# Cross-attention and mixture kernel: the turns written out, the queries' softmax shared out anew

### Which function is being tuned?

```python
qh = softmax(einsum('bcn,oc->bon', q, Wq) per head of 64, axis=-2) * SCALE
kh = softmax(einsum('bcn,oc->bon', k, Wk) per head, axis=-1)
context = einsum('bhdn,bhen->bhde', kh, vh)
out = einsum('bhde,bhdn->bhen', context, qh)
out = einsum('bcn,oc->bon', out, Wo) + bo
out = out / max(norm(out), 1e-12) * g * sqrt(DIM)
x = x + out
x = x + top2_expert_lora(layernorm(x))
```

### What does the change do?

The loop over the 14 middle turns is unrolled. In the queries' stage VectorE takes the maximum straight from PSUM and subtracts it from PSUM into `ke`; ScalarE's copy is gone, and its exponent carries the scale. The scale S_Q moves into the sum's reciprocal. POOL divides, and makes the low half one pair later. `bo` is scaled once and added in the instructions that scale M.

```diff
-            with eng.Fori(0, B - 2) as i:
-                body(Turn(i, 1), Turn(i, 0), True)
+            for i in range(B - 2):
+                body(Turn(None, i + 1), Turn(None, i), True)
...
-            def q_subtract(a, s):
-                pool.wait_ge(q_max, a.at(8, s + 1))
...
+            def q_low(a, s):
+                pool.wait_ge(qs_hi, a.at(8, s + 1))
+                nc.gpsimd.tensor_tensor(qs[:, s % 2, :, LO, :], ke[:, (s % 4) * 2:(s % 4) * 2 + 2, :],
+                                        qs[:, s % 2, :, HI, :], ALU.subtract).then_inc(qs_lo, 1)
...
-                    for s in range(PAIRS + 1):
-                        if s < PAIRS:
-                            q_subtract(a, s)
+                    for s in range(PAIRS):
+                        q_divide(a, s)
                         if s >= 1:
-                            q_divide(a, s - 1)
+                            q_low(a, s - 1)
                     for p in range(PAIRS + 1):
                         if p < PAIRS:
                             inverse_norm(a, p)
+                        if p == 0:
+                            q_low(a, PAIRS - 1)
...
-            def q_copy(a, s):
...
-                for s in range(PAIRS + 2 if a else 0):
-                    if s < PAIRS:
-                        q_copy(a, s)
-                    if 1 <= s <= PAIRS:
-                        q_exponent(a, s - 1)
-                    if s >= 2:
-                        q_high(a, s - 2)
-                    if s == 2:
+                for s in range(PAIRS if a else 0):
+                    if s == 3:
                         act.wait_ge(bd_f, a.at(1, 1))
                         nc.scalar.activation(bd[:, HI, :], bdf, ACT.Copy).then_inc(bd_hi, 1)
-                    if s == 6:
-                        act.wait_ge(m_bo, a.at(1, 1))
+                    if s == 7:
+                        act.wait_ge(m_read, a.at(4, 4))
                         nc.scalar.activation(mm[:, HI, :, :], mf, ACT.Copy).then_inc(m_hi, 1)
+                    q_exponent(a, s)
+                    if s >= 1:
+                        q_high(a, s - 1)
                 for p in range(PAIRS + 2 if a else 0):
                     if p < PAIRS:
                         sum_squares(a, p)
+                    if p == 0:
+                        q_high(a, PAIRS - 1)
...
-            def q_maximum(a, s):
...
+            def q_subtract(a, s):
+                dve.wait_ge(q_ready, a.at(8, s + 1))
+                b = Q_BANKS[s % 2][0]
+                q = ps[:, b:b + 2, :].rearrange("p t (h d) -> p (t h) d", d=DH)
+                nc.vector.tensor_reduce(qmx[:, s % 4, :], q, X, ALU.max).then_inc(q_max, 1)
+                dve.wait_ge(q_max, a.at(8, s + 1))
+                if s >= 4:
+                    dve.wait_ge(qs_lo, a.at(8, s - 3))
+                nc.vector.tensor_tensor(ke[:, (s % 4) * 2:(s % 4) * 2 + 2, :].rearrange("p t (h d) -> p (t h) d", d=DH),
+                                        q, qmx[:, s % 4, :].unsqueeze(2).to_broadcast([P, 2 * HEADS, DH]),
+                                        ALU.subtract).then_inc(q_sub, 1)
...
-            def q_low(a, s):
...
                 for j in (2 * half, 2 * half + 1):
-                    nc.vector.tensor_scalar(mf[:, j, :], ps[:, M_BANK, (j % 2) * DIM:(j % 2 + 1) * DIM],
-                                            krcp[:, j:j + 1], S_M / S_W, ALU.mult, ALU.mult).then_inc(m_read, 1)
+                    nc.vector.scalar_tensor_tensor(out=mf[:, j, :], in0=ps[:, M_BANK, (j % 2) * DIM:(j % 2 + 1) * DIM],
+                                                   scalar=krcp[:, j:j + 1], in1=bo_b[:, :], op0=ALU.mult,
+                                                   op1=ALU.add).then_inc(m_read, 1)
...
+                elif p == 0:
+                    dve.wait_ge(qs_lo, a.at(8, 7))
...
                     if a and s < PAIRS:
-                        q_maximum(a, s)
+                        q_subtract(a, s)
                     if a and 1 <= s <= PAIRS:
                         q_total(a, s - 1)
-                    if a and s >= 2:
-                        q_low(a, s - 2)
                     if f and 1 <= s <= PAIRS:
                         finish_y(f, s - 1)
...
-                    pe.wait_ge(q_copied, a.at(8, s - 1))
+                    pe.wait_ge(q_sub, a.at(8, s - 1))
```

More of the change, by code:

```diff
@@ L179, in build @@
         kr_done = sem("kr_done")
-        m_ready, m_read, m_bo, m_hi, m_split = sem("m_ready"), sem("m_read"), sem("m_bo"), sem("m_hi"), sem("m_split")
-        q_ready, q_copied, q_max, q_sub = sem("q_ready"), sem("q_copied"), sem("q_max"), sem("q_sub")
+        m_ready, m_read, m_hi, m_split = sem("m_ready"), sem("m_read"), sem("m_hi"), sem("m_split")
+        q_ready, q_max, q_sub = sem("q_ready"), sem("q_max"), sem("q_sub")
         q_exp, q_sum, q_rcp, q_nrm = sem("q_exp"), sem("q_sum"), sem("q_rcp"), sem("q_nrm")
@@ L350, in square @@
                                             ALU.add).then_inc(sq_done, 1)
-            def q_subtract(a, s):
-                pool.wait_ge(q_max, a.at(8, s + 1))
-                e = ke[:, (s % 4) * 2:(s % 4) * 2 + 2, :].rearrange("p t (h d) -> p (t h) d", d=DH)
-                m = qmx[:, s % 4, :].unsqueeze(2).to_broadcast([P, 2 * HEADS, DH])
-                nc.gpsimd.tensor_tensor(e, e, m, ALU.subtract).then_inc(q_sub, 1)
             def q_divide(a, s):
@@ L470, in q_exponent @@
                 two = ke[:, (s % 4) * 2:(s % 4) * 2 + 2, :]
-                nc.scalar.activation(two, two, ACT.Exp).then_inc(q_exp, 1)
+                nc.scalar.activation(two, two, ACT.Exp, scale=1.0 / (S_Z * S_W)).then_inc(q_exp, 1)
             def q_high(a, s):
@@ L476, in q_high @@
                     act.wait_ge(q_in[s % 2], a.at(64, 16 * (s // 2)))
-                nc.scalar.activation(qs[:, s % 2, :, HI, :], ke[:, (s % 4) * 2:(s % 4) * 2 + 2, :], ACT.Copy,
-                                     scale=S_Q).then_inc(qs_hi, 1)
+                nc.scalar.activation(qs[:, s % 2, :, HI, :], ke[:, (s % 4) * 2:(s % 4) * 2 + 2, :],
+                                     ACT.Copy).then_inc(qs_hi, 1)
             def sum_squares(a, p):
@@ L727, in q_total @@
                                      X).then_inc(q_sum, 1)
-                dve.wait_ge(q_sum, a.at(8, s + 1))
+                dve.wait_ge(q_sum, a.at(16, 2 * s + 1))
+                nc.vector.tensor_scalar(qsum[:, s % 4, :], qsum[:, s % 4, :], 1.0 / S_Q, None, ALU.mult).then_inc(q_sum, 1)
+                dve.wait_ge(q_sum, a.at(16, 2 * s + 2))
                 nc.vector.reciprocal(qrcp[:, s % 4, :], qsum[:, s % 4, :]).then_inc(q_rcp, 1)
-            def q_low(a, s):
-                dve.wait_ge(qs_hi, a.at(8, s + 1))
-                low(qs[:, s % 2, :, LO, :], ke[:, (s % 4) * 2:(s % 4) * 2 + 2, :], S_Q,
-                    qs[:, s % 2, :, HI, :]).then_inc(qs_lo, 1)
             def finish_y(f, s):
@@ L743, in m_rows @@
             def m_rows(a, half):
-                dve.wait_ge(kr_done, a.at(1, 1))
+                dve.wait_ge(kr_done, a.at(2, 2))
                 dve.wait_ge(m_ready, a.at(2, half + 1))
                 for j in (2 * half, 2 * half + 1):
-                    nc.vector.tensor_scalar(mf[:, j, :], ps[:, M_BANK, (j % 2) * DIM:(j % 2 + 1) * DIM],
-                                            krcp[:, j:j + 1], S_M / S_W, ALU.mult, ALU.mult).then_inc(m_read, 1)
+                    nc.vector.scalar_tensor_tensor(out=mf[:, j, :], in0=ps[:, M_BANK, (j % 2) * DIM:(j % 2 + 1) * DIM],
+                                                   scalar=krcp[:, j:j + 1], in1=bo_b[:, :], op0=ALU.mult,
+                                                   op1=ALU.add).then_inc(m_read, 1)
             def floor_norm(a, p):
@@ L783, in body @@
                     nc.vector.reciprocal(krcp[:, :], ksum[:, :]).then_inc(kr_done, 1)
+                    dve.wait_ge(kr_done, a.at(2, 1))
+                    nc.vector.tensor_scalar(krcp[:, :], krcp[:, :], S_M / S_W, None, ALU.mult).then_inc(kr_done, 1)
                 if f:
@@ L788, in body @@
                     nc.vector.tensor_scalar(g_b[:, :], g_b[:, :], DIM**0.5 * OS, None, ALU.mult).then_inc(g_done, 1)
-                    dve.wait_ge(g_done, 1)
+                    nc.vector.tensor_scalar(bo_b[:, :], bo_b[:, :], S_M, None, ALU.mult).then_inc(g_done, 1)
+                    dve.wait_ge(g_done, 2)
                 for o in range(CC if a else 0):
@@ L804, in body @@
                             hwt[:, HI, :, t * P:(t + 1) * P]).then_inc(ht_done, 1)
-                for s in range(PAIRS + 2):
+                for s in range(PAIRS + 1):
                     if a and s == 2:
@@ L818, in body @@
                         m_rows(a, s - 5)
[L819 to L823, removed]
                     if a and s == 7:
@@ L866, in k_pair @@
                     pe.wait_ge(ctx_split, a.at(2, 2))
-                    pe.wait_ge(q_copied, f.at(8, 8))
+                    pe.wait_ge(q_sub, f.at(8, 8))
                 elif p == 0:
@@ L985, in o_pair @@
```

(2 more changed lines are left out.)

### What does the profiler show before the change?

One profiled execution on the slowest core, in us unless ns is written; L12 is line 12 of the kernel. 1 busy time (PEld: TensorE's weight loads), 2 busy tenths in 40 slices (PEclk: granted clock), 3 DMA queues, 4 the chain that ended last, 5 costly groups with the idle time before them and its releaser, 6 DMA issues.

```text
span 2483.5 us, 43668 instructions
## 1 busy us (share of the span) xinstructions
PE 2203.8 (89%) x17264; PEld 1492.5 (60%) x17264; DVE 1724.5 (69%) x2599; ACT 1129.7 (45%) x1521; POOL 1158.3 (47%) x802
## 2 busy tenths in 40 slices
PE   5689899898998989899898998989989898998986
PEld 2456657576564756657566565765647566575764
DVE  5677858577685776757677685776757767576762
ACT  5445444444444444454454544444444444444430
POOL 0263644616355252654626446163553626446263
PEclk8899999999999999999899999999999999999998
DMA  9356664746756566565746656566565756656450
GB/s 290 97 127 137 136 120 111 145 102 136 136 121 135 109 149 128 124 123 118 148 109 136 122 116 139 106 148 120 127 128 111 157 124 132 120 115 150 74 126 35
DMA packets 695685, 315.72 MB, mean 127 GB/s; under 512 B 668880, under 2 KB 669264, under 8 KB 687184
## 3 DMA queue, kind: packets, MB, share of 16 engines
q1 hardware_dynamic: 695504, 312.86, 58.5%
HBM read 111.48 MB, written 33.55 MB: 58 GB/s over the span
## 4 chain that ended last, share of the span: by engine, by line
PE 62%; DVE 22%; issue 5%; DMA 4%; ACT 3%; POOL 2%; SPq 1%; POOLq 0%; DVEq 0%; ACTq 0%
PE ps L857 16%; PE ps L858 16%; PE ps L859 16%; DVE kx L587 6%; PE ps L905 4%; PE ps L901 4%; PE ps L902 4%; DVE qmx L719 4%; DMA kq<-kx 4%; DVE qsum L725 4%; DVE x2t L739 1%; DVE ct_m L826 1%; ACT ke L465 1%; DVE ct_m L816 1%; SPq L252 1%
## 5 line engine op out<-in xcount | busy, mean ns | idle before, releaser
L356 POOL TENSOR_TENSOR ke<-ke,qmx 128x1024 f32<-128x1024 f32 x128 | 243.6, 1903 | 511.1 <-DVE qmx L719 511.1
L587 DVE SCALAR_TENSOR_TENSOR kx<-ke,kx 128x1024 f16<-128x1024 f32 (+1 forms) x192 | 369.9, 1927 | 86.5 <-DMA kq<-kx 42.7
L857 PE MATMUL ps<-ct_m,kq 128*128 128x256 f16 x1024 | 295.2, 288 | 83.0 <-DVE ke L760 83.0
L362 POOL TENSOR_TENSOR ke<-ke,qrcp 128x1024 f32<-128x1024 f32 x128 | 337.7, 2639 | 5.0 <-DVE qrcp L729 5.0
L857 PE MATMUL ps<-kq,ct_m 128*128 128x128 f16 (+1 forms) x1536 | 315.2, 238 | 21.4 <-ACT ke L440 13.9
L857 PE MATMUL ps<-xh,wb 128*128 128x256 f16 x1024 | 280.5, 274 | 59.3 <-DVE x2t L739 56.3
L858 PE MATMUL ps<-kq,ct_m 128*128 128x128 f16 (+1 forms) x1536 | 315.2, 238 | 0.0
L859 PE MATMUL ps<-kq,ct_m 128*128 128x128 f16 (+1 forms) x1536 | 314.3, 238 | 0.0
L465 ACT ACTIVATE ke<-ps 128x1024 f32<-128x1024 f32 x128 | 131.0, 1024 | 373.2 <-PE ps L859 373.2
L858 PE MATMUL ps<-ct_m,kq 128*128 128x256 f16 x1024 | 295.3, 288 | 0.0
L859 PE MATMUL ps<-ct_m,kq 128*128 128x256 f16 x1024 | 294.4, 288 | 0.0
(11 more groups left out here) (151 smaller groups left out, 5439.4 us busy)
## 6 DMA issues: line engine op xcount, KB each, us to landing
stage<-in_x SPq DMA_DIRECT2D x32, 1024.0 KB, 5.7
x2t<-in_xt SPq DMA_DIRECT2D x64, 512.0 KB, 5.9
out<-x2t SPq DMA_DIRECT2D x64, 512.0 KB, 4.5
stage<-in_ctx SPq DMA_DIRECT2D x30, 1024.0 KB, 5.4
wb<-in_aT SPq DMA_DIRECT2D x1, 4096.0 KB, 16.8
x2t<-in_bT SPq DMA_DIRECT2D x2, 2048.0 KB, 15.7
kq<-kx SPq DMA_TRANSPOSE x256, 4.4
stage<-in_ctx SPq DMA_DIRECT2D x3, 512.0 KB, 6.5
```

Of the source, the lines that this page charges most:

```text
L356: nc.gpsimd.tensor_tensor(e, e, m, ALU.subtract).then_inc(q_sub, 1)
L362: nc.gpsimd.tensor_tensor(e, e, r, ALU.mult).then_inc(q_nrm, 1)
L587: return nc.vector.scalar_tensor_tensor(out=out_, in0=raw, scalar=scale, in1=high, op0=ALU.mult, op1=ALU.subtract)
L857: nc.tensor.matmul(acc, l_hi, r_hi, start=first, stop=False)
```

### What were the times without the change?

| | before |
|---|---|
| time, median of 3 | 2485.28 us (2483.89 to 2486.71) |
| profiled execution | 2485.34 us, span 2483.5 us |
| TensorE busy | 2203.8 us (89%) |
| VectorE busy | 1724.5 us (69%) |
| ScalarE busy | 1129.7 us (45%) |
| POOL busy | 1158.3 us (47%) |
| POOL: subtract L356, divide L362 | 128 each, mean 1903 and 2639 ns |
| VectorE: maximum L719, low halves L587 | mean 1214 and 1927 ns |
| ScalarE: copy of the queries L465 | 128, mean 1024 ns |
| mean granted TensorE clock | 0.953 of full speed |

### What did the forecast say?

It took TensorE to bound a turn: 83 us off for the jumps gave 2402 us, 26 us more for the queries' stage 2428, lowered to 2422 for shrinking finished-output waits; range 2375 to 2468 us in 8 of 10 cases.

### What happened to the run time?

The kernel now needs 1.7% less time.

The changed kernel takes 2443.91 us (median of 4 runs, 2442.26 to 2444.37), the kernel before 2485.99 us (2483.89 to 2486.86). The ratio is 0.9831, with a 95% interval of 0.9814 to 0.9848: 42 us faster.

A forecast was written before the change was run, and what follows sets the result against it.

The forecast's parts named there:

- The worth of the jumps: Loop of 14 turns: writing it out removes 13 jumps back at 6.4 us each, 83 us, giving 2402 us.
- The worth of the stage: Queries' stage: its new order makes a turn 1.6 us slower, 16 x 1.6 = 26 us, giving 2428 us.
- two more POOL passes at the stage's end: Queries' stage, before the first inverse norm: POOL does four passes where it did two divisions, costing 3.8 us.
- some 2 us of other work that leaves it: Queries' stage's tail: VectorE's two low halves behind pair 7 and a transposition wait leave, some 2 us.
- Taking another 6 us off the sum: Finished outputs' waits in the queries' stage, 56.3 us before, may shrink: 2422 us taken in place of 2428.
- one stand of VectorE, before pair 7: Queries' stage: VectorE waits for M's high half, made by ScalarE only behind pair 5's high half; no size given.
- The way to slower: Queries' stage: POOL's passes all take 2.88 us, with 1.6 us 16 x 6.5 = 104 us more, 2506 us; slower 0.03.
- The prediction's reading of the kernel before: POOL in the queries' stage: a pass takes 1.90 us free and 2.88 us beside VectorE's low half.

### Why was the prediction right in its direction and 22 us short?

The prediction was 2422 us, in a range of 2375 to 2468; the changed kernel took 2443.9 us. The main cause of the measured 42 us is the loop's 13 jumps back, which the written-out turns do without. With the turns written out and nothing else changed, the kernel took 2398.4 us against 2486.8 before, 88.4 us less. The new order of the queries' stage, alone in the loop, took 2534.5 us, 47.7 us more. The two add up to 40.7 us faster, which is the measured 42 to within 1.4 us.

**The worth of the jumps: right, and 5 us too small.** The prediction compared loop turns of 150.1 us with the one turn of 143.7 us that has no jump in front, and took 13 x 6.4 = 83 us. It measured 88.4 us, 6.8 us a jump. That turn is shorter than the loop's by more than its gap of 4.6 us (60.1 / 13), since TensorE runs at half its clock for a while behind the gap. The stretches behind the jump in the kernel before, and at the same place of the program in the changed kernel (us, busy time of each engine, granted clock PEclk, DMA):

```profile
1083.50:1088.00 4.50, 4.45 (x13) 1.72 (x14) 0.00 (x0) 0.00 (x0) 4.19 (x5) 0.62 1.27 193
```

```profile
1068.50:1073.00 4.50, 4.50 (x27) 2.13 (x26) 3.33 (x4) 2.28 (x3) 4.42 (x4) 1.00 1.10 280
```

Of the 4.5 us behind the jump TensorE was busy 4.45, but with 13 matmuls at a granted clock of 0.62 on average; without the jump it did 27 at 1.00. The first three matmuls behind the gap still follow each other every 0.22 us, those from 1084.5 to 1087.5 us every 0.43: matmuls of 512 columns at the levels of 2.4 and 1.2 GHz. TensorE had stood idle for 4.41 us just before. The first 12 matmuls took 4.28 us here and 2.58 in the changed kernel, 1.7 us lost beside the 4.41 of the gap. Over the whole span TensorE was busy for 2203.8 us in the kernel before and 2175.4 with the turns written out, with the same matmuls: 28.4 / 13 = 2.2 us a jump, which with the 4.6 of the gap are the 6.8 measured. A busy engine may be running at half speed; the clock column tells it.

**The worth of the stage: the right sign, and the term that was mis-sized.** The prediction put the new stage at 1.6 us a turn, 26 us in all. That came from two more POOL passes at the stage's end, 3.8 us, less some 2 us of other work that leaves it, which makes 1.8 and not 1.6. The changed kernel against the same kernel with the old stage, both written out, is 2443.9 - 2398.4 = 45.5 us, 2.8 us a turn. Taking another 6 us off the sum, because the waits for finished outputs might shrink, was the wrong way too. They did shrink, from 56.3 to 44.4 us, but a wait of 41.9 us for M's low half came in their place. So the sum had 20 us for the stage, and 45.5 were measured. The 5 us that the jumps gave beyond their term hid a fifth of this miss; that the total came within 22 us is in so far luck.

**What the stage lost, and to which wait.** The step that failed is this. The prediction named one stand of VectorE, before pair 7, where ScalarE makes M's high half only behind pair 5's, and gave it no term in the sum. It is there, 4.14 us in one turn and 71.7 us in all. The prediction missed its twin before pair 3: the context block's high half stands in the same way behind pair 1's, 3.08 us in one turn and 49.8 us in all. With ScalarE making both right behind the exponents of pairs 6 and 2 and nothing else moved, the kernel took 2349.1 us, 94.9 us less. So the stage's order of work cost more than the whole loss of 45.5 us; with it mended the new sharing of work is a gain of 2398.4 - 2349.1 = 49.3 us.

The loss reached the time mostly through the clock. From the context's copy to the first matmul behind the scaled output, in one turn each of the kernel before, the changed kernel and the kernel with the two high halves earlier (us, busy time of each engine, granted clock PEclk, DMA):

```profile
1139.43:1202.38 62.95, 53.91 (x405) 37.92 (x403) 49.55 (x56) 29.81 (x41) 36.72 (x17) 0.98 0.55 134
```

```profile
1122.68:1188.88 66.20, 56.88 (x404) 39.76 (x403) 44.62 (x63) 21.15 (x26) 30.50 (x17) 0.95 0.45 118
```

```profile
1079.50:1139.07 59.57, 53.36 (x404) 38.17 (x403) 48.20 (x63) 20.11 (x25) 31.86 (x16) 0.98 0.54 132
```

The matmuls are the same but for a record. The changed kernel needs 3.0 us more than the kernel before to do them and stands idle only 0.3 us more (9.3 against 9.0). With the two high halves earlier it was busy for 53.4 us and idle for 6.2. Around the two stands its granted clock was 0.88 (1145 to 1155 us) and 0.79 (1172 to 1180 us), between them 1.00 (1165 to 1172 us); TensorE had waited 3.0 and 2.4 us there. Over the whole span, against the written-out turns with the old stage, 32.1 of the 45.5 us are TensorE's busy time (2207.5 against 2175.4 us).

**Two more POOL passes at the stage's end: there, but not the main cost.** The four passes before the first inverse norm ran as the prediction said, at 1.90 and 2.13 us. The kernel of 2349.1 us has them as well. With the low halves back on VectorE, which takes them away, the kernel took 2506.8 us, 62.9 more: VectorE then has a pass of 1.16 us more in each step, and POOL's division takes 2.75 us beside it in place of 1.90. What the four passes cost alone was not measured.

**The way to slower: did not come.** It needed POOL's passes at 2.88 us. The divisions came at 1.90 us, because VectorE's low halves were gone from beside them: with these back, most took 2.75. The prediction's reading of the kernel before, 1.90 us free and 2.88 beside a low half, was too simple by one thing: the last division of a stage took 1.90 us although a low half ran beside it, which had begun 0.79 us later. The last section returns to this.

### What carries over to other kernels?

Look at the seams of a hardware loop: gaps put down to issue, one fewer than the laps, were the jumps back here, and the turn that is peeled off showed in the same trace nearly what a lap takes without one (6.4 us less, against 6.8 measured), the clock included. Two turns in a lap already gave 47.5 of the 88.4 us, in a loop that was kept. When work goes to another engine, follow each in-order list behind the moved work: a small result that a third engine waits for belongs ahead of the first instruction that waits for a long round trip, and moving two such copies, 94.9 us, was worth more here than the loss that the whole new stage had brought.

### What did the runs show of the hardware?

A jump back cost TensorE 3.9 to 5.5 us of idle time in the three kernels with a loop (4.6 in the mean in the kernel before), and 6.8 us in all. The Trainium skill, Advanced Engine Details and Errata, Control Flow Timing, gives about 51 ns for a branch and about 108 ns for a compare and branch. The mean gap is over 40 times as long, so the branch instruction alone does not make it. The Trainium skill, Advanced Engine Details and Errata, ISA Cache, gives 128 KB for TensorE, with cache lines of 16 KB or 256 instructions, and says that there are only 2 lines. An estimate from that page: 8 x 256 = 2048 instructions by the size, 512 by the lines. One turn has 17264 / 16 = 1079 matmuls and as many weight loads, 2158 instructions at least. By either estimate its start is no longer held when the jump comes.

The traces bear this out. The queue that moves instructions (transfers, MB, share of the DMA engines' time), in the kernel before and with the turns written out:

```profile
q8 instruction: 169, 2.77, 0.4%
```

```profile
q8 instruction: 135, 2.21, 0.4%
```

Each transfer has some 16 KB; the profile does not say for which engine. The kernel with the loop fetches more, though it is much shorter as code: 11 transfers fall in the one lap from 1079.14 to 1229.14 us, so each lap is fetched anew. In each of its 13 gaps one transfer begins, 1.6 to 2.4 us after TensorE's last matmul, and takes 0.9 to 1.0 us; TensorE starts again 1.6 to 1.8 us after its end, in all 13. The written-out kernel fetches as well, and no wait for issue stands in its rows. So the gap goes with a transfer that starts only inside it. No record names the transfer as what TensorE waits for, and no run keeps the jump and leaves the transfer out; that it makes the gap is an inference in so far.

VectorE and POOL seem to stop each other, rather than share. In the kernel with ScalarE's two high halves earlier, VectorE's subtraction for M's low half falls beside POOL's passes (the timelines of VectorE and of POOL, one turn):

```profile
1122.74 2.60 DVE L823 TENSOR_TENSOR ct_m<-ct_m 128x1024 f16<-128x1024 f32 x1
```

```profile
1122.36 1.90 POOL L356 TENSOR_TENSOR ke<-ke,qrcp 128x1024 f32<-128x1024 f32 x1 [1.87 <-DVE qrcp L728]
1124.22 3.11 POOL L361 TENSOR_TENSOR kx<-ke,kx 128x1024 f16<-128x1024 f32 x1
```

Alone the subtraction took 1.23 us and POOL's low half 2.13. Here the subtraction ends at 1125.34, 1.1 us behind the end of the division at 1124.26, and the low half ends 2.0 us after the subtraction does. Each looks as if it first waited for the other and then ran at its own speed. In the kernel before, a division of POOL that began 0.61 us into a low half of VectorE took 2.88 us; the last one began 0.79 us ahead of a low half and took 1.90, and that low half took 2.19 us where the next, alone, took 1.23. What began second was the longer each time. VectorE's subtraction from PSUM keeps its 1.22 us throughout. The Trainium skill, SBUF — State Buffer, Who interferes with whom, says that a VectorE instruction with two SBUF inputs contends with a POOL instruction that reads SBUF, and that one with at most one SBUF input, outside the 2-port modes, does not. By that rule the trace agrees, both ways.
